# Experts of a mixture layer: which operand of the second product stands, and where the gate is applied

**Profile.** How to read it: one execution, slowest core, us unless ns; L and a number is a source line. 1 busy time by engine, 2 the same in 40 slices (tenths; PEclk the granted TensorE clock), 3 DMA queues, 4 the chain that set the end, 5 groups by cost and what they waited for, 6 DMA issues and landing times. The chain is left out here.

```text
span 1950.9 us, 31448 instructions
## 1 busy us (share of the span) xinstructions
PE 1587.9 (81%) x10993; PEld 1098.9 (56%) x10993; DVE 1068.3 (55%) x3114; ACT 852.0 (44%) x1711; POOL 308.2 (16%) x492
## 2 busy tenths in 40 slices
PE   2878885989988899699999999899997436865288
PEld 1445552656665666566666666577774215652277
DVE  3656655887767775254545454322225964346743
ACT  0556663665665654356565655233342202321110
POOL 1222223433323331000000000000000410002030
PEclk8799997999999989899999999899998757885589
DMA  4232212000000000300000000000003000020110
GB/s 124 81 109 70 72 35 95 20 20 20 21 11 10 21 20 1 130 1 1 0 0 0 0 0 0 1 1 0 0 0 129 0 1 1 1 50 16 33 33 23
DMA packets 30271, 56.21 MB, mean 29 GB/s; under 512 B 4646, under 2 KB 25424, under 8 KB 28112
## 3 DMA queue, kind: packets, MB, share of 16 engines
q1 hardware_dynamic: 29392, 53.18, 9.3%
q0 software_dynamic: 768, 1.57, 0.3%
HBM read 38.37 MB, written 8.91 MB: 24 GB/s over the span
## 5 line engine op out<-in xcount | busy, mean ns | idle before, releaser
L1318 DVE TENSOR_REDUCE L0a_neg_max<-L0a_psA 128x1 f32<-128x512 f32 (+3 forms) x256 | 109.1, 484 | 76.9 <-PE L0a_psA L1146 73.5
L732 ACT ACTIVATE L1f_hT<-L1f_psH,w_L1f_b 128x512 f32<-128x512 f32 x132 | 89.4, 687 | 123.2 <-PE L1f_psH L769 123.2
L778 PEld LDWEIGHTS L1f_psY<-arena,L1f_hT 128*128 128x128 f32 x1024 | 119.1, 192 | 13.5 <-issue 13.4
L882 DVE SCALAR_TENSOR_TENSOR X<-L1f_psY,L1f_gates,X 128x128 f32 x128 | 36.0, 344 | 164.6 <-PE L1f_psY L778 164.6
L778 PE MATMUL L1f_psY<-arena,L1f_hT 128*128 128x128 f32 x1024 | 119.5, 275 | 0.0
L1117 ACT ACTIVATE arena<-L0a_psB 128x512 f32<-128x512 f32 (+1 forms) x192 | 90.7, 525 | 56.7 <-PE L0a_psB L1171 56.6
L2088 PE MATMUL L0f_psR<-arena,L0f_hT 128*128 128x512 f32 x192 | 101.9, 629 | 14.1 <-ACT L0f_hT L1962 11.1
L769 PE MATMUL L1f_psH<-L1f_xT,arena 128*128 128x512 f32 x224 | 104.9, 612 | 2.4 <-DVE L1f_xT L866 2.4
L1902 POOL TENSOR_TENSOR L0f_qk<-L0f_qk,L0f_part 128x512 f32<-128x512 f32 x64 | 81.1, 1267 | 149.0 <-DVE L0f_part L2170 149.0
L1493 ACT ACTIVATE L1a_probs<-L1a_psS,L1a_neg_max 128x512 f32<-128x512 f32 (+3 forms) x128 | 67.1, 527 | 67.2 <-DVE L1a_neg_max L1694 67.2
L1143 PE MATMUL L0a_psA<-L0a_k_stack,L0a_q_stack 96*128 96x512 bf16 (+3 forms) x256 | 68.2, 318 | 32.5 <-DMA L0a_k_stack<-L0a_k_rows 22.5
(11 more groups left out here) (500 smaller groups left out, 3817.8 us busy)
## 6 DMA issues: line engine op xcount, KB each, us to landing
arena<-in_L3f_gate_up SPq DMA_DIRECT2D x4, 1536.0 KB, 11.5
L0a_q_rows<-L0a_parts SPq DMA_DIRECT2D x36, 128.0 KB, 2.6
L0a_q_stack<-L0a_q_rows SPq DMA_DIRECT2D x48, 96.0 KB
L0a_k_stack<-L0a_k_rows SPq DMA_DIRECT2D x48, 96.0 KB
L0f_v_over<-L0f_v SPq DMA_DIRECT2D x8, 520.0 KB, 5.8
arena<-in_L1f_W SPq DMA_DIRECT2D x2, 2048.0 KB
L0f_v_over<-L0f_v SPq DMA_DIRECT2D x8, 390.0 KB, 3.8
arena<-in_L1a_qkv SPq DMA_DIRECT2D x1, 3072.0 KB, 10.4
```

The costliest lines, as they stand in the source:

```text
L732: act.activation(hT[:, e % 2, f, :], psH[:, f, :], ACT.Relu, bias=w["b1"][:, e % E * FC + f:e % E * FC + f + 1]).then_inc(h_ready, 1)
L778: last = pe.matmul(psY[:, e % 2, t * P:(t + 1) * P], hT[:, e % 2, f, t * P:(t + 1) * P], w["W2"][:, e, f, :], start=f == 0, stop=f == FC - 1)
L1318: last = dve.tensor_reduce(neg_max[:, n % 2, i:i + 1], psA[:, m % 2, at:at + (i + 1) * P], AX, ALU.max, negate=True)
```

**Old kernel.**

| what | value |
|---|---|
| median of three runs | 1960.07 us (1953.29 to 1960.49) |
| profiled execution's own time | 1952.67 us |
| span of the profile | 1950.9 us |
| the stage, from its first statistics to the next stage's first | 1221.39 to 1489.51 us |
| first contraction begins, last gated sum ends | 1243.56, 1487.3 us |
| TensorE matmuls busy, 1303 to 1363 us | 60.00 of 60.00 us, granted clock 0.97 |
| VectorE and ScalarE busy, same stretch | 16.39 and 22.41 us |
| DMA in that stretch | 0 GB/s |

**Task.**

```python
x = x + _L1_ffn_ref(_layernorm(x, axis=-1), ...)

def _L1_ffn_ref(x, router_w, router_b, W1, b1, W2, b2):
    logits = jnp.einsum('bsd,de->bse', x, router_w) + router_b
    topk_scores, topk_idx = jax.lax.top_k(logits, TOP_K)          # TOP_K = 2
    topk_gates = jax.nn.softmax(topk_scores, axis=-1)
    onehot = jax.nn.one_hot(topk_idx, NUM_EXPERTS, dtype=x.dtype)
    combine = jnp.einsum('bsk,bske->bse', topk_gates, onehot)
    ...
    def expert_step(acc, params):
        w1, bb1, w2, bb2, c = params
        h = jax.nn.relu(jnp.einsum('bsd,df->bsf', x, w1) + bb1)
        y = jnp.einsum('bsf,fd->bsd', h, w2) + bb2
        return (acc + y * c[..., None], None)
```

**Modification.** In the second product W2 stands now and 512 tokens of `hT` move; the result is transposed (`psY` holds D x tokens), and the four contractions of all eight experts, with the bias product among them, accumulate in one bank of `psY`. For that the gate is applied to `hT` before the product, by VectorE, in place. The gate of a token must then lie along the free axis in every partition: the turned gates (`gatesT`, 8 x 512) are stored to DRAM and read back, each expert's row into all 128 partitions, in two transfers (experts 0 and 1, then 2 to 7). At the end of a batch ScalarE copies the bank, TensorE turns it in four transposes, and VectorE adds it to `X`. The loops are written out, the tokens `xT` have two buffers instead of a copy, the spare last round is gone, and the layer norm, routing and choice of the next batch stand at earlier experts.

```diff
-    STATS_AT, NORM_AT, TURN_AT, ROUTE_AT, CHOOSE_AT, GATES_AT = 1, 2, 3, 4, 5, 6
+    STATS_AT, NORM_AT, TURN_AT, ROUTE_AT, CHOOSE_AT, GATES_AT, SPREAD_AT = 0, 0, 1, 1, 2, 3, 4
+    OUT_AT = 0
+    SOON = 2
...
+            @block.sync
+            def _(sp):
+                for b in range(B):
+                    sp.wait_ge(gatesT_ready, b + 1)
+                    sp.dma_start(gates_dram[b, :, :], gatesT[:, :]).then_inc(gates_stored, 16)
+                    sp.wait_ge(gates_stored, 16 * (b + 1))
+                    if b >= 2:
+                        sp.wait_ge(gated, (b - 1) * E * FC)
+                    for lo, hi, done in ((0, SOON, rows_soon), (SOON, E, rows_late)):
+                        sp.dma_start(rows[:, b % 2, lo:hi, :],
+                                     gates_dram[b:b + 1, lo:hi, :].to_broadcast([P, hi - lo, S])).then_inc(done, 16)
...
             @block.scalar
...
+                def copy_out(b):
+                    act.wait_ge(used, (b + 1) * E * FC)
+                    if b >= 1:
+                        act.wait_ge(out_turned, b)
+                    act.activation(yT[:, :], psY[:, b % 2, :], ACT.Copy).then_inc(out_ready, 1)
+
                 copy_tokens(0)
-                for f in range(FC):
-                    rectify(0, 0, f)
                 exp_of_margin(0)
-                with act.Fori(0, B) as b:
+                rectify(0, 0)
+                for b in range(B):
                     for e in range(E):
-                        for f in range(FC):
-                            rectify(b, e + 1, f)
-                        if e == TURN_AT:
-                            copy_tokens(b + 1)
-                        if e == CHOOSE_AT:
-                            exp_of_margin(b + 1)
+                        if b >= 1 and e == OUT_AT:
+                            copy_out(b - 1)
+                        if b + 1 < B:
+                            if e == TURN_AT:
+                                copy_tokens(b + 1)
+                            if e == CHOOSE_AT:
+                                exp_of_margin(b + 1)
+                        if e + 1 < E:
+                            rectify(b, e + 1)
+                        elif b + 1 < B:
+                            rectify(b + 1, 0)
+                copy_out(B - 1)
...
             @block.tensor
...
                 def contract(b, e):
-                    if e >= 2:
-                        pe.wait_ge(y_used, b * E + e - 1)
-                    pe.wait_ge(h_ready, b * (E * FC) + e * FC + FC)
-                    for t in range(TB):
-                        for f in range(FC):
-                            last = pe.matmul(psY[:, e % 2, t * P:(t + 1) * P], hT[:, e % 2, f, t * P:(t + 1) * P],
-                                             w["W2"][:, e, f, :], start=f == 0, stop=f == FC - 1)
-                    last.then_inc(y_done, 1)
+                    n = b * E + e
+                    if e == 0 and b >= 2:
+                        pe.wait_ge(out_ready, b - 1)
+                    for f in range(FC):
+                        pe.wait_ge(gated, n * FC + f + 1)
+                        pe.matmul(psY[:, b % 2, :], w["W2"][:, e, f, :], hT[:, e % 2, f, :],
+                                  start=e == 0 and f == 0, stop=e == E - 1 and f == FC - 1).then_inc(used, 1)
+                        if e == 0 and f == 0:
+                            pe.wait_ge(gatesT_ready, b + 1)
+                            pe.matmul(psY[:, b % 2, :], w["b2"][0:E, :], gatesT[:, :], start=False, stop=False)
+
+                def turn_out(b):
+                    pe.wait_ge(out_ready, b + 1)
+                    if b + 1 < B:
+                        pe.wait_ge(margin_ready, b + 1)
                     for t in range(TB):
+                        last = pe.transpose(psL[:, t * P:(t + 1) * P], yT[:, t * P:(t + 1) * P], core.ident)
+                    last.then_inc(out_turned, 1)
 
                 turn(pe, core, ln, 0, xn, psT, turned)
                 route(0)
-                expand(0, 0, xT_next, first=True)
-                with pe.Fori(0, B) as b:
+                expand(0, 0)
+                turn_gates(0)
+                for b in range(B):
                     for e in range(E):
...
+                        if e + 1 < E:
+                            expand(b, e + 1)
+                        elif b + 1 < B:
+                            expand(b + 1, 0)
+                        if b >= 1 and e == OUT_AT:
+                            turn_out(b - 1)
+                        if b + 1 < B:
+                            if e == TURN_AT:
+                                pe.wait_ge(gatesT_ready, b + 1)
+                                turn(pe, core, ln, b + 1, xn, psT, turned)
                         contract(b, e)
...
+                        if b + 1 < B:
+                            if e == ROUTE_AT:
+                                route(b + 1)
+                            if e == SPREAD_AT:
+                                turn_gates(b + 1)
+                turn_out(B - 1)
...
             @block.vector
...
+                def gate(b, e):
+                    n = b * E + e
+                    dve.wait_ge(*((rows_soon, 16 * (b + 1)) if e < SOON else (rows_late, 16 * (b + 1))))
+                    for f in range(FC):
+                        dve.wait_ge(h_ready, n * FC + f + 1)
+                        at = hT[:, e % 2, f, :]
+                        dve.tensor_tensor(at, at, rows[:, b % 2, e, :], ALU.mult).then_inc(gated, 1)
+
+                def take_out(b):
+                    dve.wait_ge(out_turned, b + 1)
+                    add_to_stream(dve, core, b, psL[:, :], added)
...
                     for e in range(E):
-                        dve.wait_ge(y_done, b * E + e + 1)
...
-                        for t in range(TB):
-                            x = core.X[:, b * TB + t, :]
-                            last = dve.scalar_tensor_tensor(out=x, in0=psY[:, e % 2, t * P:(t + 1) * P],
-                                                            scalar=gates[:, t, e:e + 1], in1=x,
-                                                            op0=ALU.mult, op1=ALU.add)
-                        last.then_inc(y_used, 1)
...
+                        gate(b, e)
+                        if b >= 1 and e == OUT_AT:
+                            take_out(b - 1)
+                        if b + 1 < B:
+                            if e == STATS_AT:
+                                ln.statistics(dve, b + 1, next_tokens)
+                            if e == NORM_AT:
+                                ln.finish(dve, b + 1, next_tokens, lambda t: xn[:, t, :])
+                            if e == CHOOSE_AT:
+                                choose(b + 1)
+                            if e == GATES_AT:
+                                weigh(b + 1)
+                            if e == SPREAD_AT:
+                                spread(b + 1)
+                take_out(B - 1)
+                dve.wait_ge(added, B)
```

More of the change, by code:

```diff
@@ L686, in layer1_ffn @@
         w = core.w["L1f"]
+        gates_dram = nc.dram_tensor("L1f_gates_rows", (B, E, S), F32, kind="Internal").ap()
         xn = sb("xn", [P, TB, D])
-        xT = sb("xT", [P, S])
-        xT_next = sb("xT_next", [P, S])
+        xT = sb("xT", [P, 2, S])
         hT = sb("hT", [P, 2, FC, S])
+        rows = sb("rows", [P, 2, E, S])
         logits = sb("logits", [P, TB, E])
@@ L695, in layer1_ffn @@
         gates = sb("gates", [P, TB, E])
-        gates_next = sb("gates_next", [P, TB, E])
-        best = sb("best", [P, 3, TB])
+        best = sb("best", [P, 2, TB])
         place = sb("place", [P, TB])
@@ L702, in layer1_ffn @@
         gatesT = sb("gatesT", [E, S])
+        yT = sb("yT", [P, S])
         psT, psL = (ctx.enter_context(nc.psum_tensor("L1f_ps" + c, [P, S], F32)) for c in "TL")
@@ L705, in layer1_ffn @@
         psY = ctx.enter_context(nc.psum_tensor("L1f_psY", [P, 2, S], F32))
[L706 to L710, removed]
+        (turned, xt_ready, logits_done, vec, margin_ready, exp_ready, gates_ready, gates_turned, gatesT_ready,
+         gates_stored, rows_soon, rows_late, h_done, h_ready, gated, used, out_ready, out_turned, added) = (
+            sem(n) for n in (
+                "turned xt_ready logits_done vec margin_ready exp_ready gates_ready gates_turned gatesT_ready "
+                "gates_stored rows_soon rows_late h_done h_ready gated used out_ready out_turned added").split())
         order = core.cf[:, C_ORDER8:C_ORDER8 + E].unsqueeze(1).to_broadcast([P, TB, E])
         with nc.Block() as block:
+            @block.sync
[9 more added lines that the diff above has]
+                                     gates_dram[b:b + 1, lo:hi, :].to_broadcast([P, hi - lo, S])).then_inc(done, 16)
             @block.gpsimd
             def _(pool):
-                ln.root(pool, 0)
-                with pool.Fori(0, B) as b:
-                    ln.root(pool, b + 1)
+                for b in range(B):
```

(103 more changed lines are left out.)

**Estimate beforehand.** TensorE was taken to bound the stage: minus 10 us, plus 5.5, plus a microsecond or two of small stalls, about minus 3. Predicted 1956 us, 8 times in 10 between 1947 and 1963; within 0.5%: 0.76.

**Outcome.** Change in run time: -0.31%.

The changed kernel took 1952.93 us (median of 20 runs, 1946.7 to 1961.66) against 1960.16 us for the kernel before (20 runs beside it): a ratio of 0.9969, 95% interval 0.9955 to 0.9984. By this ratio it is faster by about 6 us, and the interval leaves 3 to 9 us.

What follows compares the result with a forecast made beforehand.

Steps and rivals of the forecast that it cites:

- the spare fifth round: End of the stage's loop: one expansion (3.43 us) and one routing (2.55 us) go from TensorE.
- the shorter contractions: TensorE, each contraction: priced like an expansion, 3.43 us instead of 3.58; 0.15 us less, 32 times, 4.8 us saved.
- The 0.2 us that the bias product was to save: TensorE's bias: becomes one wide matmul, perhaps 0.2 us less each time.
- The turnings of the output: TensorE, output of the batches: four turnings give back about 1.7 us of the saving.
- where the forecast had 10: TensorE's part of the stage: shrinks by roughly 10 us, before losses at start, tail and stalls.
- gate rows coming late: Stage start: store 2.3 us, first rows 3.5 us; first contraction at about 1246 to 1247, 3 us lost.
- the lower clock behind the idle time: TensorE at the stage's start, after waiting for gate rows: perhaps 1.5 us more lost.
- The forecast's own terms: Stage start: gates turned at about 1239, then 2.3 us for the store and 3.5 us for two experts' rows.
- The tail: End of the stage: copy, turn and add cost about 1 us more.
- small stalls: Across the stage: a microsecond or two lost; little stall expected in later rounds from rows or gating.
- The way that was named for a slower kernel: Four rounds: VectorE's chain makes TensorE wait about 3 us each, clock drops, about 1972 us; slower by over 0.5%: 0.06.

Runs made afterwards that it cites:

- A fill by GpSimd: Changed kernel with the first batch's gate rows filled with 0.25 by GpSimd instead of brought by transfers: 1945.43 us, ratio 0.9946 to the kernel before.

**Why the prediction was right.**

**The direction and the sum.** The forecast was 1956 us, and most likely a change within 0.5%; the kernel took 1952.93 us, 0.9969 of before. The main cause of the gain is the spare fifth round, computed for a batch that is not there, which the change no longer computes: with it alone left out of the old kernel the time fell to 0.9962 of before and the stage from 268.12 to 261.66 us, and with it put back into the changed kernel the time returned to 1.0015. The forecast had this in its sum (one expansion of 3.43 us and one routing of 2.55 us, which measured 2.43), but as one of several terms, named after the shorter contractions. The forecast's sum was about 3 us less; the stage in the traces shows 3.78 less, and the timed ratio about 6, with 3 to 9 left open.

**The shorter contractions: right in size, and given back.** The forecast was 0.15 us less in each of 32; the traces show 3.58 us before and 3.43 after. The 0.2 us that the bias product was to save in each batch did not come: a contraction with its bias took 4.75 us before and 4.69 after. The turnings of the output in the three later batches return 1.3 us. From the first contraction's bias to the last contraction's end the stage lost 237.66 - 228.10 = 9.56 us, where the forecast had 10; 6.41 of them go with the spare round and 3.15 are left for the swap.

**The start: right in sum by luck, for two terms were wrong in opposite ways.** The forecast had 3 us for gate rows coming late and 1.5 us for the lower clock behind the idle time, 4.5 in all; measured were 1.34 us (the first contraction begins 23.51 instead of 22.17 us into the stage) and 3.39, 4.73 in all. The price of the clock was put too low. It was taken from the expansion behind a routing, which ran 5.21 us instead of 3.60; behind the idle time, the whole first contraction ran slow, 8.14 us with its bias instead of 4.75. With the idle time filled by matmuls that nobody reads, that contraction took 4.79 us, at a granted clock of 1.00 instead of 0.58, and the kernel 0.9946 of before (an interval that overlaps the changed kernel's).

The delay was put too high. The gates were turned 17.03 us into the stage, which is 1238.4 on the time axis of the trace before, where 1239 was forecast. The transfers took 1.48 us from the store's issue to the rows' issue (estimated 2.3) and 4.24 us from there to the first gating (estimated 3.5), 5.72 in all for 5.8. The forecast's own terms thus end at 1244.8, and it allowed one to two us more; from the first gating to the first contraction it took 0.74 us. In TensorE's own row the new idle time of 3.77 us stands in place of one of 2.37 us that the kernel before had ahead of its second expansion, waiting for VectorE's copy of the tokens; two buffers remove that copy, which the forecast left out.

**The tail and the stalls.** Forecast about 1 us for copying, turning and adding the last batch: measured 4.59 - 3.54 = 1.05 us. Forecast a microsecond or two of small stalls: there are none that the trace shows, TensorE waits for nothing from the first contraction to the last. The way that was named for a slower kernel, VectorE's chain holding TensorE in each round, did not occur.

**What the swap is worth by itself.** From the old kernel without its spare round to the changed kernel, that is by the swap with its gate rows and its new order of steps, the profiled stage grows by 2.68 us: 3.15 saved in the steady part, 1.40 and 3.39 lost at the start, 1.04 at the tail. The timed ratios, 0.9962 and 0.9969, have intervals that overlap, so in the whole kernel's time this loss is not shown; that the swap brought no gain is, for with the spare round put back into the changed kernel the ratio was 1.0015 (0.9995 to 1.0034). With the wait filled, the timed ratio is 0.9946 and the stage, 261.33 us, comes level with that of the old order without the spare round, 261.66.

**What to carry to other kernels.**

A change that rewrites a stage often carries a plain saving along with its idea; price each part from rows of its own, and run the plain part alone before the idea gets the credit. A new first wait on the busiest engine can be paid twice, once as idle time (3.77 us here, which put the first contraction off by 1.34) and once at the lower clock behind it (3.4 us here); a filler in the gap took 3.01 us off the stage here without making the wait any shorter. Where a trip through DRAM has slack in every later round, as it had here, only its first use counts.

**What the runs showed of the hardware that was not expected.**

The clock did not fall while TensorE was idle, nor at once when it took up work again: in the changed kernel the granted clock reads 1.00 through the 3.77 us of idle time and the first 1.05 us of the contraction behind it, then 0.51 almost to that contraction's end. In the kernel before, 2.37 us of idle time left the expansion that followed at a granted clock of 1.00 and 3.69 us. Behind routings (matmuls of 8 columns, with TensorE recorded as busy throughout) the same code came out either way: in the changed kernel the expansions behind the three routings inside the loop took 5.40, 5.40 and 3.70 us, and with the spare round put back 5.40, 5.40, 5.37 and 3.70. What decides between the two these runs do not show.

A fill by GpSimd held up a tiny VectorE step until it ended: 3.06 us instead of 0.17, ending within 0.01 us of the fill's end. The neighbouring steps over 128 x 4 values that multiply two tensors took 0.16 us under the same fill. The Trainium skill (SBUF — State Buffer, Who interferes with whom) says that VectorE and GpSimd share one pair of SBUF ports as an exclusive lock, that operations of the tensor-with-scalar kind can need that pair, under conditions on their operands, and that the later one blocks until the other is done; the trace agrees, with the 3.06 us.
